# One copy of each half of Q and K in the scratch, and gathers in 32-row and 16-row transfers

### What does this kernel compute?

```python
x = x + a_alpha * attention(ada_rmsnorm(x, t, attn_gamma_w, attn_beta_w), W_q, W_k, W_v, W_o)
x = x + f_alpha * swiglu(ada_rmsnorm(x, t, ffn_gamma_w, ffn_beta_w), gate_w, hidden_w, out_w, out_b)
# attention: 16 heads of 16 columns, over 256 tokens
attn = softmax(scale * einsum('bnqd,bnkd->bnqk', q, k), axis=-1)
o = einsum('bnqk,bnkd->bnqd', attn, v)
# then
out = ((x - mean) * rsqrt(var + 1e-5) * weight + bias + tanh(t @ lin_w.T + lin_b)) * weight + bias
```

### What was edited?

The scratch has two copies per tensor, hi and lo, instead of the three of the stack. Each spread is one transfer of 512 KB instead of one of 512 KB and one of 256 KB. Each gather of 48 rows becomes two: 32 rows (for Q hi twice, by a source of stride 0; for K lo and hi) and 16 rows (Q lo, or K hi). The waits count accordingly: one transfer per spread, eight per half of the stacks.

```diff
-GATHERS = 4
+GATHERS = 8
...
-        qk_dram = nc.dram_tensor("qk_scratch", (2, 2, SUBS, P, KT * L), f32, kind="Internal").ap()
+        qk_dram = nc.dram_tensor("qk_scratch", (2, 2, 2, P, KT * L), f32, kind="Internal").ap()
...
             def spread(t, src, done, out, b, par):
 
                 wait(sp, done, b + 1)
-                both, one = ((0, 2), (2, 3)) if t == 0 else ((1, 3), (0, 1))
-                sp.dma_start(qk_dram[par, t, both[0]:both[1]].rearrange("c p x -> p c x"),
+                sp.dma_start(qk_dram[par, t].rearrange("c p x -> p c x"),
                              plain(src[:]).rearrange("p c m q -> p c (m q)")).then_inc(out[par], 16)
-                sp.dma_start(qk_dram[par, t, one[0]],
-                             plain(src[:, 0, :, :]).rearrange("p m q -> p (m q)")).then_inc(out[par], 16)
 
             def gather(t, dst, out, half, b, par):
 
-                wait_dma(sp, out, b, par, 2)
-                rows = qk_dram[par, t].rearrange("c (d e g) x -> e (c d) (g x)", e=2, g=NG)
+                wait_dma(sp, out, b, par, 1)
+                cols = slice(HS * L * half, HS * L * (half + 1))
+                hi, lo = (qk_dram[par, t, c].rearrange("(d e g) x -> e d (g x)", e=2, g=NG)[:, :, cols] for c in range(2))
+                both = qk_dram[par, t].rearrange("c (d e g) x -> e c d (g x)", e=2, g=NG)[:, :, :, cols]
                 for e in range(2):
-                    sp.dma_start(plain(dst[par][STK * e:STK * e + ROWS, HS * half:HS * (half + 1), :]).rearrange("p s q -> p (s q)"),
-                                 rows[e][:, HS * L * half:HS * L * (half + 1)]).then_inc(qk_in[half][par], 16)
+                    first = hi[e].unsqueeze(0).to_broadcast([2, DH, HS * L]) if t == 0 else both[e]
+                    rows = plain(dst[par][STK * e:STK * e + ROWS, HS * half:HS * (half + 1), :]).rearrange("p s q -> p (s q)")
+                    sp.dma_start(rows[0:2 * DH], first).then_inc(qk_in[half][par], 16)
+                    sp.dma_start(rows[2 * DH:ROWS], (lo if t == 0 else hi)[e]).then_inc(qk_in[half][par], 16)
...
-                            wait_dma(act, q_out, i + 2, p, 2)
+                            wait_dma(act, q_out, i + 2, p, 1)
...
-                                wait_dma(act, k_out, i + 2, p, 2)
+                                wait_dma(act, k_out, i + 2, p, 1)
```

### What does the profiler show before the change?

How to read it: one execution, slowest core, us unless ns; L and a number is a source line. 1 busy time by engine, 2 the same in 40 slices (tenths; PEclk the granted TensorE clock), 3 DMA queues, 4 the chain that set the end, 5 groups by cost and what they waited for, 6 DMA issues and landing times.

```text
span 632.8 us, 14938 instructions
## 1 busy us (share of the span) xinstructions
PE 598.9 (95%) x5542; PEld 517.9 (82%) x5542; DVE 444.2 (70%) x808; ACT 335.1 (53%) x720; POOL 299.7 (47%) x371
## 2 busy tenths in 40 slices
PE   8888999999999999999989899999999999999994
PEld 7765677776777777777657799999999999999993
DVE  8665778777777888777762467667666677766764
ACT  2325676676666677767664244444444444444431
POOL 6222143343343344334210366667776666676644
PEclk9768999999999999999999899999999999999998
DMA  5957777778867677866401001111111110011110
GB/s 150 274 171 173 224 191 216 195 182 211 228 190 208 198 192 199 227 207 179 109 10 64 2 2 42 43 41 41 42 41 41 41 33 27 23 41 41 43 42 33
DMA packets 39660, 73.11 MB, mean 116 GB/s; under 512 B 4649, under 2 KB 17577, under 8 KB 39625
## 3 DMA queue, kind: packets, MB, share of 16 engines
q1 hardware_dynamic: 39624, 72.64, 41.3%
HBM read 42.60 MB, written 29.43 MB: 114 GB/s over the span
## 4 chain that ended last, share of the span: by engine, by line
PE 68%; DMA 11%; SPq 8%; DVE 5%; issue 4%; ACT 3%; POOL 1%; DVEq 0%; POOLq 0%; ACTq 0%
PE g L792 15%; PE mx L792 14%; PE st L792 14%; DMA qs<-nmt 9%; PE pv L792 7%; PE pv L1019 5%; PE st L1003 5%; SPq L280 4%; PE mx L963 3%; DVE kn L673 2%; DVE neg_max L654 2%; ACT kn L570 1%; SPq L294 1%; SPq L272 1%; PE g L906 1%
## 5 line engine op out<-in xcount | busy, mean ns | idle before, releaser
L654 DVE TENSOR_REDUCE neg_max<-mx 128x4 f32<-128x1024 f32 x128 | 156.6, 1223 | 58.2 <-PE mx L963 57.9
L510 ACT ACTIVATE prob<-st 128x1024 f32<-128x1024 f32 x128 | 131.3, 1025 | 93.8 <-PE st L1003 90.3
L444 POOL TENSOR_TENSOR qs<-prob,qs 128x256 fp32r<-128x256 f32 x128 | 101.6, 794 | 81.1 <-ACT qs L582 79.3
L792 PE MATMUL st<-xn,w_ffn 128*128 128x256 f32 x768 | 100.9, 281 | 0.0
L792 PE MATMUL mx<-xn,w_ffn 128*128 128x256 f32 x768 | 100.7, 281 | 0.0
L792 PEld LDWEIGHTS mx<-xn,w_ffn 128*128 128x128 f32 x768 | 94.6, 190 | 0.4 <-issue 0.4
L792 PEld LDWEIGHTS st<-xn,w_ffn 128*128 128x128 f32 x768 | 93.8, 188 | 0.0
L1003 PE MATMUL st<-qs,ks 64*128 64x256 f32 x512 | 65.1, 333 | 12.1 <-DMA qs<-nmt 9.5
L412 POOL TENSOR_TENSOR x_sb<-x_sb,tmp 128x512 f32 (+1 forms) x16 | 20.7, 1291 | 106.6 <-DVE tmp L691 106.6
L792 PE MATMUL pv<-w_ffn,qs 128*128 128x256 f32 x384 | 65.9, 280 | 4.0 <-POOL qs L444 3.9
L1003 PEld LDWEIGHTS st<-qs,ks 64*128 64x128 f32 x512 | 38.7, 187 | 37.8 <-DMA qs<-nmt 12.8
(11 more groups left out here) (90 smaller groups left out, 896.5 us busy)
## 6 DMA issues: line engine op xcount, KB each, us to landing
qs<-qk_scratch SPq DMA_DIRECT2D x64, 192.0 KB, 4.4
ks<-qk_scratch SPq DMA_DIRECT2D x64, 192.0 KB, 5.3
qk_scratch<-qn SPq DMA_DIRECT2D x16, 512.0 KB, 2.8
qk_scratch<-kn SPq DMA_DIRECT2D x16, 512.0 KB, 2.8
crow<-cond_rows SPq DMA_DIRECT2D x16, 384.0 KB, 3.8
x_sb<-in_x SPq DMA_DIRECT2D x16, 256.0 KB, 4.2
qk_scratch<-qn SPq DMA_DIRECT2D x16, 256.0 KB, 3.0
qk_scratch<-kn SPq DMA_DIRECT2D x16, 256.0 KB, 3.6
```

The costliest lines, as they stand in the source:

```text
L444: gp.tensor_tensor(h_lo[:, j, :], h_full[:, j, :], plain(h_hi[:, j, :]), ALU.subtract).then_inc(hl_done[j], 1)
L510: sc.activation(prob[:, k:k + 2, :, :].rearrange("p k t q -> p (k t q)"), st[:].rearrange("p e n -> p (e n)"), ACT.Exp, scale=SCALE).then_ ...
L654: ve.reduce_max(neg_max[:, u // HS, :, 0, u % HS, :], mx[:].rearrange("p e (t k) -> p e t k", t=TT), AX.X, negate=True).then_inc(max_done[ ...
L792: op = te.matmul(out, lhs(l, k), rhs(r, k), start=start and k == 0 and n == 0, stop=stop and k == tiles - 1 and n == 2)
```

### What were the times without the change?

| | |
|---|---|
| time, median of 3 runs | 631.78 us (631.27 to 633.78) |
| the profiled execution: time, span | 634.62 us, 632.8 us |
| mean granted TensorE clock | 0.974 |
| busy: PE, PEld, DVE, ACT, POOL | 95%, 82%, 70%, 53%, 47% |
| moved by DMA | 73.11 MB |
| chain that ended last: PE, DMA, SPq (issuing queue) | 68%, 11%, 8% |

### Faster or slower?

Slower: a run takes 15.5% more time than it did.

The changed kernel took 735.0 us (median of 4 runs, 730.03 to 735.2), beside 632.78 us for the kernel before (median of 4). The ratio on record is 1.1555, with a 95% interval of 1.1507 to 1.1604; these two medians alone would give 1.162. By the ratio on record it became 15.6% slower.

What follows compares the result with a forecast made beforehand. Attention was taken as TensorE-bound, with a 9.5 us wait for the maxima the most to win. Earlier landing, despite later issue, was to take back 3 to 8 us: likeliest 627 us, 8 in 10 between 619 and 640.

Steps and rivals of the forecast that it cites:

- the gathers' bytes stay: Transfer engines ahead of the maxima: gathers move unchanged bytes, while each spread loses a third, freeing the engines some 1.2 us earlier.
- 0.44 us per issue: Issuing queue: price of each of the four added gather issues, taken from the pairs of the first half.
- The backlog ahead of the maxima: Spread and gathers queued in the transfer engines before the maxima; claimed to be most of the 4.46 us until these land.
- The way to the other side: Slower case: smaller transfers cost engines what the missing copy saves; some 640 us; slower by over 0.5% given 0.24.
- 1.3 us in 14 steps: Slower case: later issue of the maxima, 1.3 us, reaches TensorE in about 14 steps.
- the slack: Slower case: a little unsized slack, subtracted from the issue delay reaching TensorE, to give some 640 us.
- the forecast path: Second half's scores: maxima issued about 1.3 us later land 0.3 to 0.8 us earlier, cutting TensorE's wait by 3 to 8 us.
- the 4.46 us: Time from issue of the second half's row maxima until they land in the Q stack, before the change; mostly backlog.
- 1.3 us net: Issuing queue: one 0.47 us issue removed, four of 0.44 us added; maxima issued at 185.6 instead of 184.34 us.

### Why was the prediction wrong?

It forecast 627 us, in a range of 619 to 640, with slower by over 0.5% at 0.24; measured were 735.0 us, against 632.78 us for the kernel before.

- **The main cause.** Q's 32-row gather names its hi rows by a source with the two copies outermost, and such a transfer ran on two of the sixteen DMA engines. With the two dims swapped, 16 rows outermost and the same bytes, stride 0 and number of transfers, the kernel took 632.84 us. With that gather alone put into the kernel before, it took 737.21 us. The trace of the changed kernel shows a DMA share of 0.13, two sixteenths, at 52 GB/s for 6 us, beginning some 2 us after the last gather was issued. The row maxima, 8 KB transfers that the next scores wait for, stood behind it: two that were issued from 221.80 us on had not moved a packet by 226.2 us, with fourteen sixteenths of the engines' time free. Four broadcasts of 128 KB a step are 0.52 MB, so at 52 GB/s they hold the two engines for some 10 us (an estimate from these rows). One step of the attention loop, 18.9 us before, took 24.7 and 26.7 us by turns.
- **The rule behind the two engines.** The Trainium skill's page "DMA: Bandwidth & Descriptors" (section "Why a DMA increments its semaphore by 16 and not by 1") has the rule: a transfer runs on the largest number of engines, up to 16, that divides the slowest dimension above one of both its access patterns. The trace agrees: two for the broadcast of [2, 16, 1024], and 896 = 64 × 14 more small packets once 16 is outermost. The same section of the Trainium skill says that the lowest-numbered engines are taken; by that the maxima, two rows each, share the broadcast's two engines. No run here shows engine numbers, but the wait until 226.2 us agrees with it.
- **The step that failed: "the gathers' bytes stay".** The prediction costed the new gathers by their bytes and by 0.44 us per issue, as if every transfer spread over all engines. The bytes did stay; the engines that move them did not. The backlog ahead of the maxima was to shrink. Instead the maxima, 4.46 us on their way before, took 6.67 us in one step and 8.24 and 8.73 us in the steps beside it; with the two dims swapped they took 1.9 us. The idle time of TensorE ahead of the softmax scores went from 12.1 to 82.8 us.
- **The way to the other side was the right place with the wrong size.** It let the smaller transfers cost the engines as much as the missing copy saves, and ended at some 640 us. Its own terms, 1.3 us in 14 steps, make 18 us and so some 650 us; no row gives the slack that brings that to 640. It had no term for the number of engines.
- **A cost left out: the clock.** While TensorE stood idle for 4.6 us the granted clock fell from 1.00 to 0.50, and four score matmuls took 0.80 us instead of 0.50 right after it. Over the whole span busy time rose by 26.4 us for the same matmuls, at a mean granted clock of 0.903 instead of 0.974. The 70.7 us of added idle time ahead of the scores were not all that the wait cost.
- **A gain of the forecast size, but not on the forecast path.** The prediction had the maxima issued about 1.3 us later and landing 0.3 to 0.8 us earlier, and so 3 to 8 us less of the wait for them. With the hi rows read by two plain transfers the kernel took 0.9922 of the time before (0.9894 to 0.9951), about 5 us less. That most of the 4.46 us was backlog held: the maxima took 1.89 us in that run. But they were issued later by nearly as much: counted from the issue of K's spread they landed after 8.1 to 8.8 us in both kernels, in the steps between 120 and 300 us where the chain of waits shows them. TensorE's wait for them did not shrink, 10.0 us against 9.5. In the profiled runs the gain lies in TensorE's busy time, 593.7 us instead of 598.9 for the same matmuls, at a mean granted clock of 0.981 instead of 0.974; that it has the forecast size is luck. Nor is the dropped copy shown to be its reason: the kernel before with its gathers merely cut into 32 and 16 rows, all three copies kept, came to 0.9924 (0.9888 to 0.9961), the same.
- **Issue time was not what decided.** Four more issues ahead of the maxima were priced at 1.3 us net. They did delay the maxima by about as much: these were issued 5.3 and 4.8 us after K's spread in two steps of the changed kernel, 3.4 and 3.5 us in two steps before. In the run with the gathers merely cut it was 5.3 us too, and yet it cost no measurable time: the transfers ahead landed sooner (3.4 us for Q's 32 rows, 4.4 us for 48), and the maxima took 1.9 to 2.4 us instead of 3.4 to 4.8. TensorE waited 7.1 us in all for the maxima, 9.5 before, and 2.4 us for K's gathers, 0.6 before.

### What carries over to other kernels?

Before costing a DMA by its bytes, look at the outermost dimension of its source. A stride-0 broadcast of two copies placed outermost left 14 of 16 engines idle, and a small urgent transfer behind it paid for that; with the 16 rows outermost and the copies inside, the loss was gone. (The destination was the same 32 rows in both; no run here varied it.) In a trace, a DMA share that stands at a small multiple of one sixteenth while a transfer is awaited is the sign to look for, and the count of small packets per transfer confirms it.

### What did the runs show that was not expected?

- Cutting each 192 KB gather into 128 KB and 64 KB, with four more issues per half, did not make the kernel slower: its ratio to the kernel before was 0.9924 (0.9888 to 0.9961). Why smaller gathers land earlier was not isolated.
- The transfers on two engines took longer to issue: 0.61 to 0.65 us each in the steps looked at, against 0.41 to 0.42 us for most plain gathers beside them. With the two dims swapped, the gathers took 0.54 to 0.62 us there, the plain 16-row ones too (0.57 us); the reason stays open.
- With the two plain transfers in place of the broadcast, the first softmax scores began at 41.5 us instead of 45.4 us, and the last of them at 335.6 us instead of 338.7. So the lead was there before the steps that the prediction was about; why was not isolated.
- That the maxima wait behind the broadcast for the same two engines is read from the packets of the trace; no run tried it by itself.
